# One bias and one store for the two tiles of a Strassen pair's first output chunk

## The chip, the cores and the metric

The kernel runs on one core of a Trainium2 chip. The metric is the time of one execution on the device in microseconds (us), the median of several runs. The core has TensorE (PE in the profile; its weight loads stand apart as PEld), VectorE (DVE), ScalarE (ACT), GpSimd (POOL) and SyncE (SP), which here only issues DMAs. SBUF is the on-chip memory of 128 partitions, PSUM the accumulator that TensorE writes. Engines run their own instruction streams in order and wait for each other on semaphores.

## The reference

For every pair (i, j) with i < j of 16 fields, a field's embedding is multiplied by the pair's own 256 x 256 matrix, the product is taken element by element with the other field's embedding, and a bias is added. The batch is 2048, so 120 pairs give 120 outputs of 2048 x 256 in float32.

```python
row_idx, col_idx = np.triu_indices(NUM_FIELDS, k=1)
p = emb_inputs[:, row_idx]
q = emb_inputs[:, col_idx]
out = jnp.einsum('bpe,pef->bpf', p, weight) * q + bias
```

## The kernel before, in words

The batch is cut into two blocks of 1024 columns (`COLS`), each into two tiles of 512 (`BANK`). A pair in a block is a pair-block, 240 in all. The 256 output features are two chunks `m` of 128 partitions, so a pair-block's output is 2 x 2 pieces of 128 x 512. Float32 precision comes from splitting every operand into a rounded part HI and a rest LO: ACT rounds (the `round_...` functions), POOL or DVE subtracts (the `low_...` functions), and every product is three matmuls (HI·HI, HI·LO, LO·HI).

A pair-block is computed in one of two ways. *Plain*: two halves (one per chunk), each of two quarters (one per tile), each quarter six matmuls of 512 columns; 24 matmuls. DVE multiplies a finished half of 1024 columns with the second field (`multiply`, L911) into the output ring, ACT adds the bias (`add_plain_bias`, L713), and SP stores 512 KB (`store_plain`, L446). *Strassen* (Winograd's form): seven products of three matmuls, 21 in all, with sums of weights on POOL, sums of the field (`t_raw`, four per row) on DVE, and sums of products in PSUM. Its four pieces come at different times: C11 after product 2, C22 after product 7, C12 after product 3, C21 after product 4. Each is a multiplication of 512 columns on DVE (`multiply_part`, L915). C22 also needs an addition first (`multiply_c22`, L930).

The work runs in rows, one for each first field and block (30 rows), and a row in turns, 158 in all. Turns are counted from 0 here, rows too. A turn `a` opens one Strassen pair-block (products 1, 5, 6, 2) and closes the one before, `b` (products 7, 3, 4), with plain work in between. Before the change a turn holds two plain halves, or one with a Strassen in it ("early" in the code). `SHARE` says how many pair-blocks of a row go by Strassen: 135 of 240.

The output ring `staged` has 14 stages of 512 columns, used in a fixed rotation. In each turn C21 and C22 of `b` take two stages, C12 of `b` the third and C11 of `a` the fourth, and then each plain half takes two. `all_stores` works out for each entry which stores must have landed before it is written (`FREED_BY`), and DVE waits for them in `free_stages`.

Before the change C11 gets its own bias of 512 columns (`add_c11_bias`, L718) and store of 256 KB (`store_c11`, L451) early in the turn after the one that opened it. C12 gets its own bias (L722) and store (L455) in that same turn: early in a turn with one half, after the bias of the first plain half in a turn with two. C21 and C22 share one bias (L726) and one store (L459).

The instruction order on each engine is written by hand in the loops `for turn in TURNS`. In a turn with two halves, which matters most below, the orders are these.

- TensorE: product 7 of `b`, 1 of `a`, 3 of `b`, plain half 0, products 5 and 6 of `a`, 4 of `b`, plain half 1, product 2 of `a`. Both halves accumulate in the same PSUM banks (`sums`), so half 1 waits until DVE has multiplied half 0 (`multiplied`, the wait in `plain`). Product 4 waits for DVE's addition for C22 (`c22_added`).
- DVE: `multiply_c22` (first `free_stages`, then the addition, then the multiplication), in a row's first turn a rest of the field sums (`low_t`, L870), `multiply` of half 0, `multiply_c12`, `add_c12` (L948), `multiply_c21`, work for the next row, `multiply` of half 1, `multiply_c11`.
- ACT: bias of the last half of the turn before, copy of product 1 (L701), bias of C11, rounding and the copy of product 5 (L707), bias of half 0, bias of C12, bias of C21 and C22.
- SP: store of the last half before, of C11, weight loads behind a finished plain pair (L425), stores of half 0 and of C12, field loads (L475), weight loads behind a Strassen pair, store of C21 and C22.

Of the kernel before, what the change touches and what calls it, by code (L numbers as in the profile page):

```python
# [68 lines left out]
class Half:  # L69


    def __init__(self, unit, m, banks, h):
        self.unit, self.m, self.banks = unit, m, banks
        self.count = CHUNKS * unit.n + m
        self.h = h
        self.before = None
        self.next = None
        self.strassens = 0


class Turn:


    def __init__(self, n, row, k, length):
        self.n, self.row, self.k, self.length = n, row, k, length
        self.a = self.b = None
        self.halves = []
        self.h = None
        self.h_c11 = None
        self.next = self.prior = None  # L90
        self.opens = False

    @property
    def left(self):
        return self.length - 1 - self.k

# [13 lines left out]
def halves_by_turn(row):  # L110

    pairs = FIELDS - 1 - row_field(row)
    share = SHARE.get(pairs, 0)
    if not share:
        return [(False, CHUNKS)] * pairs
    trail = [(False, CHUNKS)] if row == BLOCKS * ROWS - 1 else []
    while CHUNKS * (pairs - share - len(trail)) < share:
        share -= 1
    halves = CHUNKS * (pairs - share)
    halves -= CHUNKS * len(trail)  # L120
    lead = []
    while halves > 2 * share:
        lead.append((False, CHUNKS))
        halves -= CHUNKS
    counts = [1] * share
    for k in [share - 1, 0] + list(range(share - 2, 0, -1)):
        counts[k] += sum(counts) < halves
    return lead + [(True, c) for c in counts] + trail


def all_turns():
    turns, half = [], 0
    pending, last_in, unit, previous = None, {}, None, None
    plains, strassens, weights = [], [], []
    for row in range(BLOCKS * ROWS):
        blk, i = row // ROWS, row_field(row)
        seconds = second_factors(row)
        plan = halves_by_turn(row)
        first = True
        for k, (with_a, count) in enumerate(plan):  # L140
            turn = Turn(len(turns), row, k, len(plan))
            turn.b = pending
            if with_a:
# [5 lines left out]
                turn.opens, first = first, False  # L149
            else:  # L150
                pending = None
            if turn.b:
                turn.h, turn.h_c11 = half, half + 3
                half += 4
            elif turn.a:
                turn.h_c11 = half
                half += 2
            for _ in range(count):
                m = 0 if unit is None else 1
                if m == 0:  # L160
                    unit = Unit(len(plains), blk, i, seconds.pop(0))
                    plains.append(unit)
                    weights.append(unit)
                banks = SUMS if with_a or m == 1 else len(strassens) % 2
                this = Half(unit, m, banks, half)
                this.before, this.strassens = last_in.get(banks), len(strassens)
                last_in[banks] = this
                if previous:
                    previous.next = this
                previous = this  # L170
                half += 2
                turn.halves.append(this)
                unit.turn = turn.n
                if m == 1:
                    unit = None
# [121 lines left out]
def prepares(turn):  # L297

    return [half.next for half in turn.halves if half.next and half.next.count >= 2]
# [19 lines left out]
def all_stores():  # L319
    counts, holder, freed_by = [0] * STAGES, [None] * STAGES, {}  # L320
    for t in TURNS:
        tiles = [(t.h, 2), (t.h + 2, 1)] if t.b else []
        tiles += [(t.h_c11, 1)] if t.a else []
        for h, length in tiles + [(half.h, 2) for half in t.halves]:
            freed_by[h] = sorted({holder[(h + k) % STAGES] for k in range(length)} - {None})
            counts[h % STAGES] += 1
            for k in range(length):
# [7 lines left out]
def interaction_kernel(nc, xt, wt, bt, out):  # L335
    with ExitStack() as ctx:
# [85 lines left out]
        def _(sp):  # L422
# [26 lines left out]
            def store_c11(s, h):  # L449
                sp.wait_ge(s_biased, 3 * s.n + 1)  # L450
                sp.dma_start(out_cols[:, s.pair, 0, block_tile(s.blk, 0)], one_stage(h)).then_inc(stored[h % STAGES], 16)  # L451

            def store_c12(s, h):
                sp.wait_ge(s_biased, 3 * s.n + 2)
                sp.dma_start(out_cols[:, s.pair, 0, block_tile(s.blk, 1)], one_stage(h)).then_inc(stored[h % STAGES], 16)  # L455

            def store_c2(s, h):
                sp.wait_ge(s_biased, 3 * s.n + 3)
                sp.dma_start(out_cols[:, s.pair, 1, block_cols(s.blk)], two_stages(h)).then_inc(stored[h % STAGES], 16)  # L459
# [32 lines left out]
            for turn in TURNS:  # L492
                a, b = turn.a, turn.b
                if turn.prior:
                    store_plain(turn.prior.halves[-1])
                if b:
                    store_c11(b, turn.prior.h_c11)
                early = len(turn.halves) == 1
                if early and b:
                    store_c12(b, turn.h + 2)  # L500
# [11 lines left out]
                if b:  # L512
                    store_c2(b, turn.h)
            store_plain(TURNS[-1].halves[-1])
# [4 lines left out]
        def _(pe):  # L519
            def plain(turn, half, t):  # L520
# [8 lines left out]
                if turn.k == 0 and half is turn.halves[0]:  # L529
# [61 lines left out]
            def product_3(b):  # L591
                product(C12_BANK[b.n % 2], W_S4, x_part(b, 1, 1), False, True, p3_done)
# [11 lines left out]
            for turn in TURNS:  # L604
                a, b = turn.a, turn.b
                if b:
                    product_7(b)
                if a is None:
                    plain(turn, turn.halves[0], 0)
                    plain(turn, turn.halves[0], 1)  # L610
# [3 lines left out]
                    plain(turn, turn.halves[1], 0)  # L614
                    plain(turn, turn.halves[1], 1)
                    continue
                product_1(turn, a)
                if len(turn.halves) == 2:
                    if b:
                        product_3(b)  # L620
                    plain(turn, turn.halves[0], 0)
                    plain(turn, turn.halves[0], 1)
# [4 lines left out]
                    plain(turn, turn.halves[1], 0)  # L627
                    plain(turn, turn.halves[1], 1)
                else:
# [3 lines left out]
                    plain(turn, turn.halves[0], 0)  # L633
# [3 lines left out]
                    plain(turn, turn.halves[0], 1)  # L637
                product_2(a)

        @block.scalar  # L640
        def _(act):
# [33 lines left out]
            def round_row(row, t):  # L675
                if row >= 2:

                    act.wait_ge(plain_done, LAST_TURN[row - 2].halves[-1].count + 1)
# [37 lines left out]
            def add_c11_bias(s, h):  # L716
                act.wait_ge(s_multiplied, 4 * s.n + 1)
                nc.scalar.activation(one_stage(h), one_stage(h), ACTF.Identity, bias=bias(s, 0)).then_inc(s_biased, 1)  # L718

            def add_c12_bias(s, h):  # L720
                act.wait_ge(s_multiplied, 4 * s.n + 3)
                nc.scalar.activation(one_stage(h), one_stage(h), ACTF.Identity, bias=bias(s, 0)).then_inc(s_biased, 1)  # L722

            def add_c2_bias(s, h):
                act.wait_ge(s_multiplied, 4 * s.n + 4)
                nc.scalar.activation(two_stages(h), two_stages(h), ACTF.Identity, bias=bias(s, 1)).then_inc(s_biased, 1)  # L726

            round_weights(TURNS[0].halves[0])
            round_row(0, 0)
            round_row(0, 1)  # L730
            round_weights(TURNS[0].halves[1])
            for turn in TURNS:
# [5 lines left out]
                if turn.prior:  # L738
                    add_plain_bias(turn.prior.halves[-1])
# [4 lines left out]
                early = len(turn.halves) == 1  # L744
                if early:
                    round_a12(a)
                    copy_p5(a)
                if b:
                    add_c11_bias(b, turn.prior.h_c11)
                if early and b:  # L750
                    add_c12_bias(b, turn.h + 2)
                if coming:
                    round_a11(coming)
                if early and ready:
                    round_weights(ready[-1])
                if a and not early:
                    round_a12(a)
                    copy_p5(a)
                if ready and not early:
# [15 lines left out]
                if not early:  # L775
                    add_plain_bias(turn.halves[0])
                    if b:
                        add_c12_bias(b, turn.h + 2)
# [4 lines left out]
            add_plain_bias(TURNS[-1].halves[-1])  # L783

        @block.gpsimd
        def _(pool):
# [44 lines left out]
            low_weights(TURNS[0].halves[0])  # L831
            low_weights(TURNS[0].halves[1])
            for turn in TURNS:
# [7 lines left out]
                early = len(turn.halves) == 1  # L841
                if early:
# [3 lines left out]
                if ready and early:  # L846
                    low_weights(ready[-1])
                if a and not early:
                    low_a12(a)
                if ready and not early:  # L850
# [9 lines left out]
        def _(dve):  # L860
# [57 lines left out]
            def multiply_c11(s, h):  # L918
                wait_second(s)
# [15 lines left out]
            def multiply_c12(s, h):  # L935
                free_stages(h)
# [87 lines left out]
```

## Time and profile before

| | us |
|---|---|
| median of three runs (1237.3 to 1237.46) | 1237.42 |
| the profiled execution | 1236.77 |
| its span, first to last instruction | 1235.0 |
| PE busy (99%), 5375 matmuls | 1223.6 |
| PEld busy (82%) | 1008.7 |
| ACT busy (83%) | 1023.5 |
| DVE busy (79%) | 974.5 |
| POOL busy (64%) | 788.8 |

In the slices of the page TensorE's busy digit is 9 in all but the last, and its granted clock is at full speed throughout. The DMA engines are 82% busy on average, at 288 GB/s, nearly all of it on the one queue that SP feeds. The busy time of a matmul group is modelled at its end, so the distance from the start of one group to the start of the next is the better measure of what it takes.

### The profile page before, as it was taken

To read this page: it belongs to the slowest core of one execution; us is meant where nothing else is said; L and a number is where in the kernel's file an instruction comes from. 1 tells how busy PE (TensorE), PEld (TensorE's weight loads), DVE (VectorE), ACT (ScalarE), POOL (GpSimd) and SP (SyncE) were. 2 spreads that over 40 slices of the span, in tenths; PEclk is the share of its full clock that TensorE was granted. 3 is DMA by queue.
4 is the path that set the end of the run, shared out by engine and by line. 5 is a ranking of instruction groups with operands and counts; after the bars stand their busy time and mean duration, and the time that the engine had idled before them with its cause. 6 is when DMAs were issued, how large, how long until landed. Compare 5 with 4: busy or idle time off the path is not lost.

```text
span 1235.0 us, 18996 instructions
## 1 busy us (share of the span) xinstructions
PE 1223.6 (99%) x5375; PEld 1008.7 (82%) x5375; DVE 974.5 (79%) x1257; ACT 1023.5 (83%) x1784; POOL 788.8 (64%) x1294
## 2 busy tenths in 40 slices
PE   9999999999999999999999999999999999999998
PEld 7878888888888888888878788888888888888886
DVE  5688898887878787786767789888888787878765
ACT  5678898888888888887867788898888888888886
POOL 2266776767767676766623766766766676767662
PEclk9999999999999999999999999999999999999999
DMA  8968987787777888879988788886987778798885
GB/s 318 332 228 292 316 306 278 283 291 278 279 263 257 281 280 298 299 267 347 369 324 291 232 290 318 303 296 240 320 285 254 271 266 296 253 309 296 292 304 221
DMA packets 144311, 355.81 MB, mean 288 GB/s; under 512 B 15952, under 2 KB 16080, under 8 KB 144208
## 3 DMA queue, kind: packets, MB, share of 16 engines
q1 hardware_dynamic: 144208, 354.61, 81.8%
q8 instruction: 44, 0.72, 0.2%
q14 instruction: 59, 0.48, 0.1%
HBM read 102.88 MB, written 251.66 MB: 287 GB/s over the span
## 4 chain that ended last, share of the span: by engine, by line
PE 96%; DVE 1%; ACT 1%; DMA 0%; issue 0%; SPq 0%; ACTq 0%; DVEq 0%
PE parts L543 52%; PE sums L534 40%; PE parts L534 5%; DVE x_split L864 1%; DVE staged L911 1%; ACT x_split L686 1%; DMA fields<-xt 0%; ACT staged L713 0%; ACT w_plain L649 0%; SPq L480 0%; SPq L425 0%; DVEq L907 0%; ACTq L685 0%; ACTq L648 0%
## 5 line engine op out<-in xcount | busy, mean ns | idle before, releaser
L534 PE MATMUL sums<-x_split,w_plain 128*128 128x512 f32 x2244 | 556.9, 389 | 2.4 <-DVE staged L911 2.1
L534 PEld LDWEIGHTS sums<-x_split,w_plain 128*128 128x128 f32 x2244 | 420.6, 188 | 91.7 <-issue 4.5
L543 PE MATMUL parts<-t_split,w_strassen 128*128 128x512 f32 x1620 | 428.6, 389 | 0.0
L915 DVE TENSOR_TENSOR staged<-parts,fields 128x512 f32<-128x512 f32 x540 | 360.6, 684 | 8.6 <-DMA out<-staged 4.0
L543 PEld LDWEIGHTS parts<-t_split,w_strassen 128*128 128x128 f32 x1620 | 304.1, 188 | 63.1
L911 DVE TENSOR_TENSOR staged<-sums,fields 128x1024 f32<-128x1024 f32 x187 | 228.7, 1223 | 150.5 <-PE sums L534 148.9
L713 ACT ACTIVATE staged<-staged,biases 128x1024 f32<-128x1024 f32 x210 | 241.9, 1152 | 100.7 <-DVE staged L911 100.6
L543 PE MATMUL parts<-x_split,w_strassen 128*128 128x512 f32 x1215 | 319.6, 389 | 0.0
L543 PEld LDWEIGHTS parts<-x_split,w_strassen 128*128 128x128 f32 x1215 | 228.0, 188 | 47.4
L789 POOL TENSOR_TENSOR w_plain<-raw,w_plain 128x256 fp32r<-128x256 f32 x210 | 157.3, 749 | 151.1 <-ACT w_plain L649 150.9
L822 POOL TENSOR_TENSOR w_strassen<-raw,w_strassen 128x384 fp32r<-128x384 f32 x135 | 152.0, 1126 | 157.6 <-ACT w_strassen L668 157.2
L726 ACT ACTIVATE staged<-staged,biases 128x1024 f32<-128x1024 f32 x135 | 155.2, 1150 | 34.8 <-DVE staged L915 34.8
L948 DVE TENSOR_TENSOR parts<-parts,p 128x512 f32<-128x512 f32 x135 | 93.6, 693 | 58.3 <-PE parts L543 57.8
L811 POOL TENSOR_TENSOR w_strassen<-raw,w_strassen 128x128 fp32r<-128x128 f32 x135 | 66.7, 494 | 109.7 <-ACT w_strassen L655 109.5
L707 ACT COPY p<-parts 128x512 f32<-128x512 f32 x135 | 79.0, 585 | 39.4 <-PE parts L543 35.0
L816 POOL TENSOR_TENSOR w_strassen<-s_raw,w_strassen 128x256 fp32r<-128x256 f32 x135 | 102.0, 756 | 1.3
L722 ACT ACTIVATE staged<-staged,biases 128x512 f32<-128x512 f32 x135 | 96.3, 713 | 3.4 <-DVE staged L915 2.6
L718 ACT ACTIVATE staged<-staged,biases 128x512 f32<-128x512 f32 x135 | 97.7, 724 | 0.0
L649 ACT CAST w_plain<-raw 128x256 fp32r<-128x256 f32 x210 | 84.5, 402 | 13.5 <-PE parts L534 6.3
L930 DVE TENSOR_TENSOR parts<-parts,p 128x512 f32<-128x512 f32 x135 | 93.1, 689 | 0.0
L864 DVE TENSOR_TENSOR x_split<-fields,x_split 128x1024 fp32r<-128x1024 f32 x60 | 80.2, 1348 | 7.5 <-ACT x_split L686 7.1
L701 ACT COPY parts<-parts 128x512 f32<-128x512 f32 x135 | 78.0, 577 | 0.0
(25 smaller groups left out, 971.5 us busy)
## 6 DMA issues: line engine op xcount, KB each, us to landing
out<-staged SPq DMA_DIRECT2D x345, 512.0 KB, 4.5
out<-staged SPq DMA_DIRECT2D x270, 256.0 KB, 3.4
raw<-wt SPq DMA_DIRECT2D x240, 256.0 KB, 4.1
fields<-xt SPq DMA_DIRECT2D x136, 256.0 KB, 5.1
fields<-xt SPq DMA_DIRECT2D x3, 1024.0 KB, 9.9
fields<-xt SPq DMA_DIRECT2D x2, 512.0 KB, 5.3
biases<-bt SPq DMA_DIRECT2D x1, 120.0 KB, 8.1
```

Of the source, the lines that this page charges most:

```text
L534: mm = pe.matmul(bank, w_plain[:, w, m, PLAIN_BLOCK[m][c]], x_split[:, turn.row % 2, x, c, tile(t)], start=(c == 0 and w == HI and x == HI ...
L543: mm = pe.matmul(parts[:, bank], w_strassen[:, w, weights], samples(x), start=(opens and w == HI and x == HI), stop=(closes and w == LO), ...
L713: nc.scalar.activation(two_stages(half.h), two_stages(half.h), ACTF.Identity, bias=bias(half.unit, half.m)).then_inc(biased, 1)
L718: nc.scalar.activation(one_stage(h), one_stage(h), ACTF.Identity, bias=bias(s, 0)).then_inc(s_biased, 1)
L722: nc.scalar.activation(one_stage(h), one_stage(h), ACTF.Identity, bias=bias(s, 0)).then_inc(s_biased, 1)
L726: nc.scalar.activation(two_stages(h), two_stages(h), ACTF.Identity, bias=bias(s, 1)).then_inc(s_biased, 1)
L789: nc.gpsimd.tensor_tensor(w_plain[:, LO, half.m], raw_of(half.unit)[:, half.m::2], w_plain[:, HI, half.m].bitcast(F32), ALU.subtract).then ...
L816: nc.gpsimd.tensor_tensor(w_strassen[:, LO, W_S1:W_S2 + 1], s_raw[:], w_strassen[:, HI, W_S1:W_S2 + 1].bitcast(F32), ALU.subtract).then_in ...
L822: nc.gpsimd.tensor_tensor(w_strassen[:, LO, W_A12:W_S4 + 1], raw_of(s)[:, A12:A11 + 1], w_strassen[:, HI, W_A12:W_S4 + 1].bitcast(F32), AL ...
L911: nc.vector.tensor_tensor(two_stages(half.h), done, fields[:, place(*second_key(u)), m], ALU.mult).then_inc(multiplied, 1)
L915: nc.vector.tensor_tensor(one_stage(h), parts[:, bank], fields[:, place(*second_key(s)), m, tile(t)], ALU.mult).then_inc(s_multiplied, 1)
L948: nc.vector.tensor_tensor(parts[:, C12_BANK[s.n % 2]], parts[:, CHAIN[s.n % 2]], p5[:], ALU.add).then_inc(c12_added, 1)
```

## The change

C11 and C12 of a Strassen pair-block take two neighbouring stages. They are written one turn apart, C11 at the end of the turn that opens the pair and C12 in the next, and then get one bias of 1024 columns and one store of 512 KB, at the place where C12 had its own. The wait for the two stages stands before C11 is written. Plain work is now counted in quarters, so a turn can hold four, two or one of them, and a half can end in a later turn than it began. One more pair-block goes by Strassen: in the last row, whose ten Strassen turns now hold 2, 2, 2, 1, 1, 1, 1, 2, 2 and 2 quarters instead of nine turns with eight times one half and once two; a last turn of one whole plain pair stands at the end as before. In turns of one quarter the products have another order. `early` is now a property of a turn: one or two quarters. Product 3 gets a wait for the first field's rest where its pair opened a row.

```diff
     @property
+    def early(self):
+        return 0 < len(self.quarters) <= 2
...
-    halves = CHUNKS * (pairs - share)
-    halves -= CHUNKS * len(trail)
+    quarters = 4 * (pairs - share - len(trail))
+    if quarters < 2 * share:
+
+        twos = quarters - share
+        counts = [2] * (twos // 2) + [1] * (share - twos) + [2] * (twos - twos // 2)
+        return [(True, c) for c in counts] + trail
...
             turn.b = pending
+            if turn.b:
+                turn.h_m1 = staged
+                staged += 2
             if with_a:
...
+                turn.h_m0 = staged
+                staged += 2
...
-        tiles = [(t.h, 2), (t.h + 2, 1)] if t.b else []
-        tiles += [(t.h_c11, 1)] if t.a else []
-        for h, length in tiles + [(half.h, 2) for half in t.halves]:
-            freed_by[h] = sorted({holder[(h + k) % STAGES] for k in range(length)} - {None})
+        tiles = [t.h_m1] if t.b else []
+        tiles += [t.h_m0] if t.a else []
+        for h in tiles + [half.h for half in t.ended]:
+            freed_by[h] = sorted({holder[h % STAGES], holder[(h + 1) % STAGES]} - {None})
...
+            def store_strassen(s, m, h):
+                sp.wait_ge(s_biased, CHUNKS * s.n + m + 1)
+                sp.dma_start(out_cols[:, s.pair, m, block_cols(s.blk)], two_stages(h)).then_inc(stored[h % STAGES], 16)
...
-                if turn.prior:
-                    store_plain(turn.prior.halves[-1])
-                if b:
-                    store_c11(b, turn.prior.h_c11)
-                early = len(turn.halves) == 1
-                if early and b:
-                    store_c12(b, turn.h + 2)
+                if turn.prior and turn.prior.ended:
+                    store_plain(turn.prior.ended[-1])
+                if turn.early and b:
+                    store_strassen(b, 0, turn.prior.h_m0)
...
-                if not early:
-                    store_plain(turn.halves[0])
-                    if b:
-                        store_c12(b, turn.h + 2)
+                if len(turn.ended) == 2:
+                    store_plain(turn.ended[0])
+                if not turn.early and b:
+                    store_strassen(b, 0, turn.prior.h_m0)
...
             def product_3(b):
+                turn = TURNS[b.turn - 1]
+                if turn.opens:
+                    pe.wait_ge(x_lo_ready, TILES * (turn.row + 1))
...
+                else:
+                    product_1(turn, a)
+                    if b:
+                        product_7(b)
+                    product_5(a)
+                    if b:
+                        product_3(b)
+                    product_6(a)
+                    if b:
+                        product_4(b)
+                    plain(turn, *quarters[0])
+                    product_2(a)
...
+            def add_strassen_bias(s, m, h):
+
+                act.wait_ge(s_multiplied, 4 * s.n + 3 + m)
+                nc.scalar.activation(two_stages(h), two_stages(h), ACTF.Identity, bias=bias(s, m)).then_inc(s_biased, 1)
...
-                if not early:
-                    add_plain_bias(turn.halves[0])
-                    if b:
-                        add_c12_bias(b, turn.h + 2)
+                if len(turn.ended) == 2:
+                    add_plain_bias(turn.ended[0])
+                if not turn.early and b:
+                    add_strassen_bias(b, 0, turn.prior.h_m0)
                 if b:
-                    add_c2_bias(b, turn.h)
+                    add_strassen_bias(b, 1, turn.h_m1)
...
             def multiply_c12(s, h):
-                free_stages(h)
                 dve.wait_ge(p3_done, s.n + 1)
-                multiply_part(s, C12_BANK[s.n % 2], 0, 1, h)
+                multiply_part(s, C12_BANK[s.n % 2], 0, 1, h + 1)
...
                 if a:
-                    multiply_c11(a, turn.h_c11)
+                    multiply_c11(a, turn.h_m0)
```

## Rows read from the trace of the kernel before

**Rows 1.** The page's first part: busy time of TensorE, share, instructions.

```profile
PE 1223.6 (99%) x5375; PEld 1008.7 (82%) x5375; DVE 974.5 (79%) x1257; ACT 1023.5 (83%) x1784; POOL 788.8 (64%) x1294
```

**Rows 2.** Table by stretches: stretch, its length, busy us (count) per engine, clock, DMA.

```profile
80.00:120.00 40.00, 40.00 (x178) 32.95 (x177) 35.28 (x46) 31.04 (x56) 26.49 (x40) 1.00 0.82 279
```

**Rows 3.** Longest wait of TensorE: engine, line, releaser, total us, times, longest.

```profile
PE sums L534 <- DVE staged L911: 2.1, 2, 1.3
```

**Rows 4.** The page's groups: line, engine, shapes, count; busy us, mean ns; idle before.

```profile
L726 ACT ACTIVATE staged<-staged,biases 128x1024 f32<-128x1024 f32 x135 | 155.2, 1150 | 34.8 <-DVE staged L915 34.8
...
L722 ACT ACTIVATE staged<-staged,biases 128x512 f32<-128x512 f32 x135 | 96.3, 713 | 3.4 <-DVE staged L915 2.6
L718 ACT ACTIVATE staged<-staged,biases 128x512 f32<-128x512 f32 x135 | 97.7, 724 | 0.0
```

**Rows 5.** Timeline of turn 13: start us, length us, engine, line, operation.

```profile
90.69 0.71 ACT L722 ACTIVATE staged<-staged,biases 128x512 f32<-128x512 f32 x1
90.81 0.33 SPq L446 DMA_DIRECT2D out<-staged  x1
...
91.43 0.33 SPq L455 DMA_DIRECT2D out<-staged  x1
91.81 0.65 SPq L425 DMA_DIRECT2D raw<-wt  x1
...
92.39 2.88 PE L534 MATMUL sums<-x_split,w_plain 128*128 128x512 f32 x12
92.45 0.69 DVE L930 TENSOR_TENSOR parts<-parts,p 128x512 f32<-128x512 f32 x1
92.49 0.65 SPq L459 DMA_DIRECT2D out<-staged  x1
...
93.18 0.69 DVE L915 TENSOR_TENSOR staged<-parts,fields 128x512 f32<-128x512 f32 x1
...
94.85 0.69 DVE L870 TENSOR_TENSOR t_split<-t_raw,t_split 128x512 fp32r<-128x512 f32 x1 [0.98 <-ACT t_split L695]
95.11 2.20 PE L543 MATMUL parts<-t_split,w_strassen 128*128 128x512 f32 x9
...
95.46 1.22 DVE L911 TENSOR_TENSOR staged<-sums,fields 128x1024 f32<-128x1024 f32 x1
...
97.16 2.88 PE L534 MATMUL sums<-x_split,w_plain 128*128 128x512 f32 x12
```

**Rows 6.** Line view: landings of the DMAs at 90.81, 91.43, 91.81, 92.49, in order.

```profile
DMA to landing us min/median/max: 2.7/2.7/2.7
...
DMA to landing us min/median/max: 3.1/3.1/3.1
...
DMA to landing us min/median/max: 4.0/4.0/4.0
...
DMA to landing us min/median/max: 4.7/4.7/4.7
```

**Rows 7.** Timeline: a plain half that waited for DVE's multiplication of the one before.

```profile
680.30 1.23 DVE L911 TENSOR_TENSOR staged<-sums,fields 128x1024 f32<-128x1024 f32 x1 [0.65 <-PE sums L534]
...
681.67 2.97 PE L534 MATMUL sums<-x_split,w_plain 128*128 128x512 f32 x12 [0.83 <-DVE staged L911]
```

**Rows 8.** Timeline of turns 13 and 14: the next late store, and the work after it.

```profile
100.09 0.71 ACT L722 ACTIVATE staged<-staged,biases 128x512 f32<-128x512 f32 x1
...
107.36 2.88 PE L534 MATMUL sums<-x_split,w_plain 128*128 128x512 f32 x12
```

**Rows 9.** Timeline of a turn with one half: its start, and the copy of product 1.

```profile
1203.82 0.84 PE L543 MATMUL parts<-t_split,w_strassen 128*128 128x512 f32 x3
...
1205.76 0.58 ACT L701 COPY parts<-parts 128x512 f32<-128x512 f32 x1
```

**Rows 10.** Timeline of the end: the last two stores.

```profile
1229.29 0.33 SPq L459 DMA_DIRECT2D out<-staged  x1
...
1231.71 0.33 SPq L446 DMA_DIRECT2D out<-staged  x1
```

More of the change, by code:

```diff
@@ L86, in __init__ @@
         self.a = self.b = None
[L87 to L89 removed]
+        self.quarters = []
+        self.begun, self.ended = [], []
+        self.h_m0 = None
+        self.h_m1 = None
         self.next = self.prior = None
@@ L137, in all_turns @@
         seconds = second_factors(row)
-        plan = halves_by_turn(row)
-        first = True
+        plan = quarters_by_turn(row)
+        first, quarter = True, 0
         for k, (with_a, count) in enumerate(plan):
@@ L149, in all_turns @@
                 turn.opens, first = first, False
+                turn.h_m0 = staged
+                staged += 2
             else:
                 pending = None
[L152 to L157, printed above, removed]
-            for _ in range(count):
[L159 to L175, printed above, removed]
+            for _ in range(count):
+                m, t = quarter // TILES % CHUNKS, quarter % TILES
+                if t == 0:
+                    if m == 0:
+                        unit = Unit(len(plains), blk, i, seconds.pop(0))
+                        plains.append(unit)
+                        weights.append(unit)
+                    banks = SUMS if with_a or m == 1 else len(strassens) % 2
+                    half = Half(unit, m, banks)
+                    half.before, half.strassens = last_in.get(banks), len(strassens)
+                    half.opens = quarter == 0
+                    last_in[banks] = half
+                    if previous:
+                        previous.next = half
+                    previous = half
+                    turn.begun.append(half)
+                turn.quarters.append((half, t))
+                if t == TILES - 1:
+                    half.h = staged
+                    staged += 2
+                    turn.ended.append(half)
+                    unit.turn = turn.n
+                quarter += 1
             if turns:
@@ L297, in prepares @@
 def prepares(turn):
-    return [half.next for half in turn.halves if half.next and half.next.count >= 2]
+    return [half.next for half in turn.begun if half.next and half.next.count >= 2]
 def has_t(row):
@@ L512, in _ @@
                 if b:
-                    store_c2(b, turn.h)
-            store_plain(TURNS[-1].halves[-1])
+                    store_strassen(b, 1, turn.h_m1)
+            store_plain(TURNS[-1].ended[-1])
             for h in range(STAGES):
@@ L528, in plain @@
                         pe.wait_ge(s_multiplied, 4 * (half.strassens - 1))
-                if turn.k == 0 and half is turn.halves[0]:
+                if half.opens:
                     pe.wait_ge(x_lo_ready, TILES * turn.row + t + 1)
@@ L632, in _ @@
                     product_5(a)
-                    plain(turn, turn.halves[0], 0)
+                    plain(turn, *quarters[0])
                     product_6(a)
@@ L676, in round_row @@
                 if row >= 2:
-                    act.wait_ge(plain_done, LAST_TURN[row - 2].halves[-1].count + 1)
+                    act.wait_ge(plain_done, LAST_TURN[row - 2].ended[-1].count + 1)
                     if row - 2 in LAST_STRASSEN:
@@ L737, in _ @@
                     round_weights(ready[0])
-                if turn.prior:
-                    add_plain_bias(turn.prior.halves[-1])
+                if turn.prior and turn.prior.ended:
+                    add_plain_bias(turn.prior.ended[-1])
                 if a:
@@ L840, in _ @@
                     sum_s1_s3_s2(coming)
-                early = len(turn.halves) == 1
-                if early:
+                if turn.early:
                     low_a12(a)
@@ L845, in _ @@
                     low_a11(coming)
-                if ready and early:
+                if ready and turn.early:
                     low_weights(ready[-1])
-                if a and not early:
+                if a and not turn.early:
                     low_a12(a)
-                if ready and not early:
+                if ready and not turn.early:
                     low_weights(ready[-1])
@@ L987, in _ @@
                 if b:
-                    multiply_c21(b, turn.h)
-                if not early:
+                    multiply_c21(b, turn.h_m1)
+                if not turn.early:
                     prepare_row(turn)
@@ L992, in _ @@
                     low_t(turn.row + 1, T1)
-                multiply(turn.halves[-1])
+                if turn.ended:
+                    multiply(turn.ended[-1])
                 if a:
-                    multiply_c11(a, turn.h_c11)
+                    multiply_c11(a, turn.h_m0)
                 prepare_row_late(turn)
```

141 lines of the change are left out of this document (65 added, 76 removed).

## The prediction, made before the changed kernel was run

> **What bounds the kernel now.** I read the page's busy times first: TensorE is busy 99% of the span [rows 1]. Then the table by stretches: from 80 us on, TensorE is busy for all 40.00 us of a 40 us stretch, at a granted clock of 1.00, while ACT, DVE and the DMAs have room [rows 2]; the stretches up to 600 us, and from 720 to 1200 us, read the same. Twelve matmuls take 95.11 - 92.39 = 2.72 us from the start of one group to the next [rows 5], so one takes 0.227 us. Then the list of waits: the largest that TensorE has on another engine is 2.1 us in two pieces, behind DVE's multiplication of a plain half [rows 3]. So time taken from ACT or from the DMAs buys nothing by itself. The time changes by what TensorE executes, by a wait that newly reaches it, and by the two ends. The last question is then put to the timeline: for each of ACT's, DVE's and SP's instructions that the change moves, how far is it from TensorE?
>
> **One more Strassen pair-block.** 24 matmuls become 21: 3 x 0.227 = 0.68 us less, all of it on the path.
>
> **One bias for two.** 135 x (0.713 + 0.724) = 194 us of ACT become 136 x 1.150 = 156 us [rows 4]. ACT loses 38 us. No row shows TensorE held by ACT's biases, so I cost this at nothing. What covers it is TensorE's full timeline. The stores of 256 KB go from 270 to none, those of 512 KB rise by 134; the bytes stay the same.
>
> **The ring: where a store moves towards its reader.** This is the term that decides. Before, the two stages of C22 in a turn with two plain halves, after another two such turns, were held by C11 of two turns ago, stored early in the turn before, and by C12 of the turn before that. Now they are held by a C1 (C11 and C12 together) whose second half comes in the turn before, behind plain half 0, and whose bias and store stand at that turn's very end. Count the ring in entries of two stages, seven in all. A turn with two halves takes four: C2, C1, half 0, half 1. So the C2 of turn n takes the place of the C1 opened in turn n - 2, seven entries earlier, which is completed in turn n - 1. Going through the plan, this holds where turns n - 2 and n - 1 are both Strassen turns with two halves: turns 13 to 17, and 92 to 96 in the second block. In all other turns the store that frees an entry is issued at least 6 us before its reader.
>
> In turn 13 (rows 5 show it before the change) the bias of C12 starts at 90.69. DVE's chain before it is held by plain half 0 and sums for the next row and does not get shorter, so the joint bias starts there too, takes 1.15 us instead of 0.71, and the store follows 0.03 us later as in [rows 5], at 91.87. The reader, the addition for C22 (L930), stood at 92.45, just 0.6 us later. A store of 512 KB takes 2.7 us here with nothing ahead of it [rows 6].
>
> When does C1 land? The four DMAs before land at 90.81 + 2.7 = 93.5, 91.43 + 3.1 = 94.5, 91.81 + 4.0 = 95.8 and 92.49 + 4.7 = 97.2 [rows 5, 6]: one behind the other. The last, 512 KB, comes 1.4 us after the one ahead of it; C12's 256 KB came 1.0 after the plain half. Lower bound for C1: 91.87 + 2.7 = 94.6, as if it were alone. Upper bound: 97.2, behind everything. Behind the plain half by 1.4 it would be 94.9; C12's landing with 256 KB more at that rate (0.7) gives 95.2. The row nearest to it is the plain half's store in the same place, so I take the queue position and the middle, 95.05: 3.2 us after its issue.
>
> The Trainium skill, "DMA: Bandwidth & Descriptors", section "Anatomy of one DMA", fits a DMA as about 2.0 us fixed plus its bytes at 436 GB/s; that fit is for the GpSimd path, and for 512 KB it would be an estimate of 3.2 us even without a queue. The plain half's 2.7 us disagrees with that, and the measurement decides for the lower bound. By the row alone the four sites below would cost 3.2 us together, by the page's fit 5.2.
>
> What is queued behind the waiting DVE: the addition, C22's multiplication 0.73 us later, the rest of a field sum (L870, only in a row's first turn, about 0.6), the multiplication of half 0 (0.6 after that began, 1.22 long), then TensorE's plain half 1, which started 0.14 us after such a multiplication ended in [rows 7]. With 0.1 for the hand-over from the DMA that is 0.1 + 0.73 + 0.6 + 0.61 + 1.22 + 0.14 = 3.40 us from landing to TensorE [rows 5, 7]. TensorE wanted half 1 at 97.16. So the wait is 95.05 + 3.40 - 97.16 = 1.29 us; with the bounds, 0.8 and 3.4. Product 4 needs only the addition (95.9) and stood at 96.47, so it is not late at the middle value.
>
> The same pattern stands three more times, in turns 16, 92 and 95, which also open a row: the bias of C12 starts at 121.41, 700.18 and 730.88, and half 1 6.46 to 6.47 us later, as in turn 13. The four cost 4 x 1.29 = 5.2 us, bounds 3.2 and 13.8. TensorE has no idle time behind them in which to make it up.
>
> Turns 14 and 93: C12's bias at 100.09 gives a landing at 100.09 + 1.15 + 0.03 + 3.2 = 104.5; without the field sum the chain is 2.8, so half 1 could start at 107.3, and it stood at 107.36 [rows 8], now 1.29 later still. Nothing. Turns 15 and 94 issue earlier against their reader, and 17 and 96 have one half, where product 4 and the half come later against the landing: nothing, up to 0.6 each if the DMAs are slow.
>
> **Quarter turns.** Four turns of 27 matmuls (6.1 us) in the last row. Product 6 comes 2.72 us after the turn's start instead of 4.08, and needs ACT's copy of product 1. In a turn with one half that copy ended 1205.76 + 0.58 - 1203.82 = 2.52 after the start [rows 9]. The cover is 0.2 us, in the two of the four that follow the end of a half. Bounds: nothing, and 0.95 each if the copy falls behind by one more bias of 1.15; I take 0.2 in all, by the row.
>
> **The end.** The joint bias puts the last C2 store 0.45 us later, to 1229.74 instead of 1229.29 [rows 10]; the last store's bias waits for DVE anyway. Between them stay 2.0 us for 512 KB that took 1.4 in the queue. Bounds 0 and 0.7 (the 256 KB that come later); I take 0.2. The start is unchanged.
>
> **Sum.** -0.68 + 5.16 + 0.2 + 0.2 = +4.9 us. The profiled execution took 1236.77, so 1241.7 by its own time; the median of the runs lies 0.65 above it, so 1242.3.
>
> **Rivals.**
> The ring wait is hidden (not slower). C1 would have to land by 97.16 - 3.40 = 93.76, 1.9 us after its issue, or DVE's chain be shorter than its rows. For it: DVE has idle time in each turn, and the gaps between its instructions may close when it is behind. Against: 2.7 us for the same size at the same place. Then -0.68 + 0.4 remains: 1237.1. Chance 18%.
>
> The landing is late. C1 shares the queue with the weights and the C2 store issued 0.3 to 1.1 us behind it, and lands with them at 97.2: 4 x 3.44 = 13.8 instead of 5.2 us, 1250.9. For it: field loads and weights are interleaved with stores all along. Against: the four landings in rows 6 keep their order of issue. Chance 9%.
>
> ACT's 38 us reach the path. It would take a wait on ACT behind TensorE's; the most that could go is the 2.1 us of [rows 3], which stand before the first joint bias of their row and wait for DVE. With -0.68 that is 1234.6 at best. Chance 3%.
>
> **How the numbers follow.** The forecast has 70%; its own range is 1239.5 to 1246, from the four waits at 0.8 to 2.0 us and up to 1 us more in the quarter turns and at the end. About 0.2%, 2.5 us, is what a measurement of this kernel can tell from no change. Faster: the third rival, 3%. Same: the first, 18%, and the lowest part of the forecast, 3%. Slower: the rest, 76%. The range from 1236.8 to 1248.5 leaves out the third rival, most of the second and a little of the first.
>
> **What would show it.** Right: DVE's L930 addition idle for some 2.5 to 3 us on an out store in turns 13, 16, 92 and 95, and TensorE's plain half 1 there waiting about 1.3 us for DVE's multiplication; TensorE's waits on DVE's multiplication going from 2.1 to about 7 us; matmuls 5372; ACT's busy time some 38 us less. Wrong: TensorE without these waits (the first rival), waits above 2.5 us each (the second), or waits in turns 14 and 17 or in the quarter turns that I cost at almost nothing.

## The result, and the profile after

The changed kernel took 1244.58 us (median of four runs, 1243.81 to 1245.24) against 1237.44 for the kernel before, 7.1 us more; the ratio is 1.0058, with an interval of 1.0046 to 1.0070. It is slower, as forecast, and 2.3 us above the forecast of 1242.3. The profiled execution took 1243.81 with a span of 1242.0, 7.0 more than before.

The first part of the page after, which answers to [rows 1]:

```profile
PE 1224.5 (99%) x5372; PEld 1007.7 (81%) x5372; DVE 978.1 (79%) x1261; ACT 1003.8 (81%) x1653; POOL 795.8 (64%) x1300
```

TensorE runs three matmuls less. ACT's busy time falls by 20 us, while its groups of Strassen biases fall by 39: from 97.7 + 96.3 + 155.2 before to 310.1 (272 of 1150 ns). Instructions of ACT that follow closely overlap a little, and the page counts overlapped time once: the bias of C1 and that of C2 at 90.61 below take 2.18 us together, less than twice 1.15. None of the 20 us shows in the time. The next rows are waits of the changed kernel, which answer to [rows 3] (engine, line, releaser, total us, times, longest):

```profile
DVE parts L947 <- DMA out<-staged: 10.4, 5, 2.6
PE sums L537 <- DVE staged L927: 8.1, 7, 1.5
PEld parts L546 <- ACT parts L724: 0.8, 2, 0.4
```

DVE's addition for C22 (L947 now) waits five times for a store; before, DVE waited for stores at other writes (5.8 us in five pieces), but never there. TensorE's wait for DVE's multiplication of a plain half has gone from 2.1 us in two pieces to 8.1 in seven. Turn 13 after the change, from the timeline, to be read beside [rows 5] (start us, length us, engine, line):

```profile
90.61 2.18 ACT L742 ACTIVATE staged<-staged,biases 128x1024 f32<-128x1024 f32 x2
...
91.77 0.34 SPq L465 DMA_DIRECT2D out<-staged  x1
...
92.31 2.88 PE L537 MATMUL sums<-x_split,w_plain 128*128 128x512 f32 x12
...
94.99 0.70 DVE L947 TENSOR_TENSOR parts<-parts,p 128x512 f32<-128x512 f32 x1 [2.54 <-DMA out<-staged]
95.03 2.20 PE L546 MATMUL parts<-t_split,w_strassen 128*128 128x512 f32 x9
...
95.72 0.69 DVE L931 TENSOR_TENSOR staged<-parts,fields 128x512 f32<-128x512 f32 x1
...
95.86 1.02 POOL L839 TENSOR_TENSOR w_strassen<-raw,w_strassen 128x384 fp32r<-128x384 f32 x1
...
96.33 1.10 DVE L886 TENSOR_TENSOR t_split<-t_raw,t_split 128x512 fp32r<-128x512 f32 x1
...
97.36 1.21 DVE L927 TENSOR_TENSOR staged<-sums,fields 128x1024 f32<-128x1024 f32 x1
...
98.71 2.98 PE L537 MATMUL sums<-x_split,w_plain 128*128 128x512 f32 x12 [1.48 <-DVE staged L927]
```

The joint store of C1 is issued at 91.77, DVE's addition starts 3.2 us later, at 94.99, after 2.54 us of idle time, and TensorE's plain half 1 starts at 98.71. Its nine matmuls before began at 95.03 and need 2.04 us, so it is 1.64 us late. The twelve matmuls after it took 0.11 us more than the usual 2.72, so the site costs 1.75. The other three sites, from the timeline:

```profile
127.41 0.70 DVE L947 TENSOR_TENSOR parts<-parts,p 128x512 f32<-128x512 f32 x1 [2.54 <-DMA out<-staged]
...
131.11 3.00 PE L537 MATMUL sums<-x_split,w_plain 128*128 128x512 f32 x12 [1.47 <-DVE staged L927]
...
708.28 0.70 DVE L947 TENSOR_TENSOR parts<-parts,p 128x512 f32<-128x512 f32 x1 [2.56 <-DMA out<-staged]
...
711.98 3.00 PE L537 MATMUL sums<-x_split,w_plain 128*128 128x512 f32 x12 [1.48 <-DVE staged L927]
...
740.76 0.70 DVE L947 TENSOR_TENSOR parts<-parts,p 128x512 f32<-128x512 f32 x1 [2.52 <-DMA out<-staged]
...
744.49 3.01 PE L537 MATMUL sums<-x_split,w_plain 128*128 128x512 f32 x12 [1.47 <-DVE staged L927]
```

These are turns 16, 92 and 95, with the same waits within 0.04 us. Four times 1.75 is 7.0 us. The fifth wait of DVE is in turn 14, 0.26 us, and reaches nothing. Less the three matmuls (0.68), plus 0.57 us of small waits named below, the sum is 6.89. From the first group into `sums` to the last group of the kernel TensorE's timeline is 1214.70 us before and 1221.66 after, 6.96 more; the 0.07 us between are smaller pieces.

### The profile page after: what moved, and what is told of

Its sections match the earlier page's. It is cut to its first block, busy times and chain, and to the rows that moved or that the text cites. A ratio compares the mean times of both kernels' runs of the same rounds, so it can differ in the third digit from the quotient of the medians.

```text
span 1242.0 us, 18506 instructions
## 1 busy us (share of the span) xinstructions
PE 1224.5 (99%) x5372; PEld 1007.7 (81%) x5372; DVE 978.1 (79%) x1261; ACT 1003.8 (81%) x1653; POOL 795.8 (64%) x1300
## 2 busy tenths in 40 slices
DMA packets 124867, 355.77 MB, mean 286 GB/s; under 512 B 13792, under 2 KB 13920, under 8 KB 124768
## 4 chain that ended last, share of the span: by engine, by line
PE 91%; DVE 4%; ACT 2%; issue 1%; DMA 1%; DVEq 0%; SPq 0%; ACTq 0%
PE parts L546 50%; PE sums L537 37%; PE parts L537 5%; DVE staged L927 2%; DMA out<-staged 1%; DVE x_split L880 1%; ACT x_split L709 1%; DVE staged L931 0%; DMA fields<-xt 0%; ACT staged L742 0%; DVE parts L947 0%; ACT staged L736 0%; DVE t_raw L893 0%; ACT t_split L718 0%; ACT w_plain L672 0%
## 5 line engine op out<-in xcount | busy, mean ns | idle before, releaser
L537 PEld LDWEIGHTS sums<-x_split,w_plain 128*128 128x128 f32 x2220 | 415.8, 188 | 98.1 <-POOL w_plain L806 7.5
L742 ACT ACTIVATE staged<-staged,biases 128x1024 f32<-128x1024 f32 x272 | 310.1, 1150 | 43.6 <-DVE staged L931 42.4
L736 ACT ACTIVATE staged<-staged,biases 128x1024 f32<-128x1024 f32 x208 | 239.5, 1151 | 98.2 <-DVE staged L927 97.8
L806 POOL TENSOR_TENSOR w_plain<-raw,w_plain 128x256 fp32r<-128x256 f32 x208 | 157.3, 756 | 162.6 <-ACT w_plain L672 162.4
L839 POOL TENSOR_TENSOR w_strassen<-raw,w_strassen 128x384 fp32r<-128x384 f32 x136 | 151.8, 1116 | 160.8 <-ACT w_strassen L691 160.4
L828 POOL TENSOR_TENSOR w_strassen<-raw,w_strassen 128x128 fp32r<-128x128 f32 x136 | 71.8, 528 | 93.9 <-ACT w_strassen L678 92.6
L947 DVE TENSOR_TENSOR parts<-parts,p 128x512 f32<-128x512 f32 x136 | 93.9, 690 | 12.3 <-DMA out<-staged 10.4
L845 POOL TENSOR_TENSOR w_strassen<-raw,w_strassen 128x128 fp32r<-128x128 f32 x136 | 72.8, 536 | 6.3 <-ACT w_strassen L696 6.3
L817 POOL TENSOR_TENSOR s_raw<-s_raw,raw 128x128 f32<-128x128 f32 x136 | 76.3, 561 | 0.0
```

The lines of the kernel that those rows point to most:

```text
L537: mm = pe.matmul(bank, w_plain[:, w, m, PLAIN_BLOCK[m][c]], x_split[:, turn.row % 2, x, c, tile(t)], start=(c == 0 and w == HI and x == HI ...
L736: nc.scalar.activation(two_stages(half.h), two_stages(half.h), ACTF.Identity, bias=bias(half.unit, half.m)).then_inc(biased, 1)
L806: nc.gpsimd.tensor_tensor(w_plain[:, LO, half.m], raw_of(half.unit)[:, half.m::2], w_plain[:, HI, half.m].bitcast(F32), ALU.subtract).then ...
L839: nc.gpsimd.tensor_tensor(w_strassen[:, LO, W_A12:W_S4 + 1], raw_of(s)[:, A12:A11 + 1], w_strassen[:, HI, W_A12:W_S4 + 1].bitcast(F32), AL ...
L947: nc.vector.tensor_tensor(parts[:, C22_BANK], parts[:, CHAIN[s.n % 2]], p5[:], ALU.add).then_inc(c22_added, 1)
```

## The experiments

The theory: TensorE is late at four places because C2's two stages are freed by the joint store, issued a moment before, and DVE's chain from its addition to TensorE's half 1 is 3.7 us long. The main rival: the joint bias and store cost the time by their size and place on ACT, SP and the DMAs.

**1. Another ring order.** Only stage numbers change, and with them the stores that a write waits for.

```diff
-                turn.h_m0 = staged
-                staged += 2
...
+            if with_a:
+                turn.h_m0 = staged
+                staged += 2
...
-        tiles = [t.h_m1] if t.b else []
+        tiles = ([t.h_m1] if t.b else []) + [half.h for half in t.ended]
         tiles += [t.h_m0] if t.a else []
-        for h in tiles + [half.h for half in t.ended]:
+        for h in tiles:
```

> The changed kernel with one thing different: in each turn the two stages of C1 are taken from the ring after those of the plain halves instead of before them. Every instruction, its size and its order on every engine stay; only stage numbers and the stores that a write waits for differ. C2 of turn n then takes the place of half 0 of turn n - 2 in the ten late places. Theory (the loss is the ring wait at turns 13, 16, 92, 95): the four waits of 2.54 us on an out store and the four waits of TensorE of 1.48 us go, 4 x 1.75 = 7.0 us come back, 1237.4 or slightly below (1236.8 to 1238). Rival (the loss is the joint bias or the joint store itself, by their place and size on ACT, SP and the DMAs): nothing moves, 1244 to 1245.

Measured: 1238.74 us against 1237.65 for the kernel before beside it, ratio 1.0009 (1.0000 to 1.0018). The rival falls: with the same instructions in the same order, about 6 of the 7 us come back. Turn 13 there:

```profile
92.82 0.69 DVE L948 TENSOR_TENSOR parts<-parts,p 128x512 f32<-128x512 f32 x1
...
95.00 0.61 ACT L719 CAST t_split<-t_raw 128x512 fp32r<-128x512 f32 x1
...
95.64 0.69 DVE L887 TENSOR_TENSOR t_split<-t_raw,t_split 128x512 fp32r<-128x512 f32 x1 [1.41 <-ACT t_split L719]
...
96.25 1.22 DVE L928 TENSOR_TENSOR staged<-sums,fields 128x1024 f32<-128x1024 f32 x1
...
97.61 2.74 PE L538 MATMUL sums<-x_split,w_plain 128*128 128x512 f32 x11
```

The addition has no wait behind it, and half 1 starts 4.85 us after half 0 (92.76), against 4.77 in [rows 5]. The time stays above the 1236.8 to 1238 that the theory gave, and the trace shows two places.

The first is at the same four sites. The joint bias makes ACT's rounding of the field sum T3 (L719) later, so DVE's rest of that sum waits 1.41 us for it instead of the 0.98 of [rows 5], and half 1 comes 0.1 us late. With a slower group behind each of these stops that is 0.19 us a site, 0.75 in all. In the changed kernel the longer ring wait covers it.

The second is product 6 (a row of the waits, and the timeline of the turn after one with two halves):

```profile
PEld parts L547 <- ACT parts L725: 1.3, 4, 0.4
```

```profile
255.99 0.58 ACT L725 COPY parts<-parts 128x512 f32<-128x512 f32 x1
...
256.62 1.23 PEld L547 LDWEIGHTS parts<-t_split,w_strassen 128*128 128x128 f32 x6 [0.41 <-ACT parts L725]
```

Product 6 waits there for ACT's copy of product 1. At the end of a turn with two halves ACT now has two biases of 1.15 us in a row where it had 0.71 and 1.14, so everything behind them on ACT is 0.44 later. TensorE loses 0.57 us by it in two such turns, here and in the changed kernel alike.

**2. Stores apart, on the same ring.** C11 and C12 get back their own biases and stores (the functions of the kernel before), in the changed kernel's neighbouring stages.

```diff
-                    store_strassen(b, 0, turn.prior.h_m0)
+                    store_c12(b, turn.prior.h_m0 + 1)
...
-                    add_strassen_bias(b, 0, turn.prior.h_m0)
+                    add_c12_bias(b, turn.prior.h_m0 + 1)
```

> The ring, the 136 pair-blocks and the turns of the changed kernel, but C11 and C12 again with a bias of 512 and a store of 256 KB each, at the places where the kernel before had them, in the two neighbouring stages. Theory: C2 of turn 13 still waits for C12's store, only now issued about 0.4 us earlier and landing about 3.1 us later, so the four waits shrink by 0.4 to 0.6 us each: 2 us less than the changed kernel, 1242 to 1243. Rival (the joint bias and store cost the time): all of it comes back, 1237.

Measured: 1241.01 us, ratio 1.0025 (1.0015 to 1.0035), 1 us below what the theory gave. Turn 13:

```profile
92.43 0.33 SPq L470 DMA_DIRECT2D out<-staged  x1
...
95.65 0.70 DVE L967 TENSOR_TENSOR parts<-parts,p 128x512 f32<-128x512 f32 x1 [2.12 <-issue]
...
97.00 0.72 DVE L906 TENSOR_TENSOR t_split<-t_raw,t_split 128x512 fp32r<-128x512 f32 x1
...
99.00 1.16 PE L548 MATMUL sums<-x_split,w_plain 128*128 128x512 f32 x4 [0.69 <-DVE staged L947]
```

The store at 92.43 is C12's, and DVE starts 3.2 us behind it as in the changed kernel. The wait stays, with the stores as small as before, so neither the joint bias nor the joint store makes it; the ring's rotation does. Half 1 is 0.85 us late instead of 1.64, for two reasons. The addition's idle time falls from 2.54 to 2.12, about the 0.44 us by which the bias is shorter. And the field sum's rest took 0.72 us instead of 1.10, which the expectation had not counted; nor had it counted that product 6 no longer waits for ACT's copy.

**3. The field sum behind half 0.**

```diff
-                if turn.k == 0 and has_t(turn.row):
+                opens_late = turn.n in (13, 16, 92, 95)
+                if turn.k == 0 and has_t(turn.row) and not opens_late:
                     low_t(turn.row, T3)
...
                     multiply(turn.ended[0])
+                    if opens_late:
+                        low_t(turn.row, T3)
```

> The changed kernel, but in turns 13, 16, 92 and 95 DVE works out the rest of the field sum T3 after the multiplication of plain half 0 instead of before it. Theory (TensorE waits for a chain on DVE: landing, addition, multiplication, field sum, half 0): the chain gets shorter by the 1.03 us from the field sum's start to that of half 0, so the four waits go from 1.63 to 0.6 us: 4.1 us less than the changed kernel, 1240 to 1241. Rival (TensorE waits for the store itself or for product 4): nothing moves, 1244 to 1245.

Measured: 1240.99 us, ratio 1.0027 (1.0018 to 1.0037).

```profile
96.03 0.70 DVE L947 TENSOR_TENSOR parts<-parts,p 128x512 f32<-128x512 f32 x1 [2.58 <-DMA out<-staged]
...
97.38 1.21 DVE L927 TENSOR_TENSOR staged<-sums,fields 128x1024 f32<-128x1024 f32 x1
...
98.73 1.39 PE L537 MATMUL sums<-x_split,w_plain 128*128 128x512 f32 x5 [0.50 <-POOL w_plain L806]
```

DVE waits for the store as long as ever, 2.58 us, and TensorE's lateness falls to 0.62 to 0.68 at the four sites, as the theory gave. From the addition's start to TensorE it is 2.70 us here and 3.72 in the changed kernel. So TensorE waits for the chain on DVE and not for the store itself. The row names GpSimd as the releaser; by the semaphores of the code it is DVE's multiplication, which ended 0.14 us before, as in [rows 7].

**4. GpSimd later.**

```diff
+                if turn.n in (13, 16, 92, 95):
+                    pool.wait_ge(multiplied, turn.ended[0].count + 1)
                 if a and not turn.early:
                     low_a12(a)
```

> The changed kernel, but in turns 13, 16, 92 and 95 GpSimd waits for DVE's multiplication of plain half 0 before it takes the rests of the weights (L839, L806). In the changed kernel the field sum's rest took 1.08 to 1.11 us there beside these, against 0.69 alone in the kernel before, which the prediction had used. Theory (DVE and GpSimd hold each other up there): the field sum takes 0.7 us, the four waits shrink by 0.4 each, 1.6 us less than the changed kernel, 1242.5 to 1243.3. Rival (it is slow for another reason, the DMAs or the PSUM): it stays at 1.1 us and the time at 1244 to 1245.

Measured: 1243.24 us, ratio 1.0045 (1.0033 to 1.0058).

```profile
97.73 0.68 DVE L888 TENSOR_TENSOR t_split<-t_raw,t_split 128x512 fp32r<-128x512 f32 x1
...
98.33 1.22 DVE L929 TENSOR_TENSOR staged<-sums,fields 128x1024 f32<-128x1024 f32 x1
...
99.63 1.02 POOL L839 TENSOR_TENSOR w_strassen<-raw,w_strassen 128x384 fp32r<-128x384 f32 x1 [2.33 <-DVE staged L929]
99.69 0.47 PE L537 MATMUL sums<-x_split,w_plain 128*128 128x512 f32 x1 [1.07 <-DVE staged L929]
```

With GpSimd's instruction moved behind it, the field sum's rest takes 0.68 us and half 1 is 1.21 to 1.24 us late instead of 1.64. The part of the lateness that the prediction missed is this instruction of GpSimd beside DVE's.

**5. C12 early, and both repairs.** C12, the joint bias and the joint store stand early in every Strassen turn, first with the changed kernel's ring, then with that of the first experiment too.

```diff
-                if turn.early and b:
+                if a and b:
                     store_strassen(b, 0, turn.prior.h_m0)
...
-                    if b:
-                        add_strassen_bias(b, 0, turn.prior.h_m0)
+                if a and b:
+                    add_strassen_bias(b, 0, turn.prior.h_m0)
                 if coming:
...
-                    if turn.early:
+                    if a:
                         multiply_c12(b, turn.prior.h_m0)
```

> The changed kernel with its own ring, but in every turn that opens a Strassen pair C12 is multiplied right behind C22, and the joint bias and the joint store stand where C11's stood before, early in the turn; so also in turns with two plain halves. Theory: the store that C2 of turns 13 to 17 and 92 to 96 waits for is issued some 5 us earlier, the four waits go, and so do the small waits of TensorE for ACT's copy of product 1 after such turns (four of about 0.15 us in the kernel with the other ring order); 7.0 us and a little more come back, 1236.9 to 1238. Rival (the loss hangs on the ring's rotation or on the joint store as such, not on when that store is issued): 1242 to 1245.

> The changed kernel with both repairs, C1 behind the plain halves in the ring and C12 with the joint bias and store early in every Strassen turn. Theory: neither leaves a wait for the other to take away, so the time is that of the fifth experiment within 0.3 us, 1236.9 to 1238, and the best of these kernels. Rival (the two act on different waits): 0.5 us or more below each alone.

Measured: 1242.34 us (ratio 1.0040, 1.0027 to 1.0053) and 1242.57 (1.0043, 1.0029 to 1.0056). The theory's level was missed in both, and the first of them lies where the rival had it (1242 to 1245); that the second repair adds nothing to the first held. From the timeline of the first of them, turns 12 and 13:

```profile
86.37 1.15 ACT L742 ACTIVATE staged<-staged,biases 128x1024 f32<-128x1024 f32 x1 [2.23 <-DVE staged L931]
...
88.64 0.70 DVE L964 TENSOR_TENSOR parts<-parts,p 128x512 f32<-128x512 f32 x1 [1.17 <-ACT p L730]
...
92.47 1.21 DVE L927 TENSOR_TENSOR staged<-sums,fields 128x1024 f32<-128x1024 f32 x1
...
93.79 3.00 PE L537 MATMUL sums<-x_split,w_plain 128*128 128x512 f32 x12 [0.48 <-issue]
```

Yet it is not for the rival's reason: DVE's waits for a store at this addition are gone, so an earlier issue does take them away. In their place ACT, in order, waits 2.23 us at the joint bias for C12, the copy of product 5 behind it is late, DVE's `add_c12` waits 1.17 us for that copy, and DVE multiplies the last half of turn 12 at 92.47 instead of 90.04 as in the changed kernel. Half 0 of turn 13 is then 0.65 us late and half 1 another 0.30, and much the same at the other three places; with the slower groups behind these stops that is some 1.15 us a place. Turns 15 and 94 lose 0.35 us each. A bias behind the copy of product 5 might avoid this; no run shows it.

**6. 135 pair-blocks.** The ring of the first experiment without the extra Strassen pair-block and its quarter turns.

```diff
-    while 4 * (pairs - share - len(trail)) < share:
+    while 4 * (pairs - share - len(trail)) < 2 * share:
```

> The kernel of the first experiment (C1 behind the plain halves in the ring), with 135 pair-blocks by Strassen instead of 136, so without turns of one quarter. Theory: three matmuls more and nothing else on the path: 0.7 us above the first experiment, 1239 to 1240. Rival (the four turns of one quarter cost more than the pair-block saves): below the first experiment, 1238 or less.

Measured: 1238.92 us, ratio 1.0012 (1.0003 to 1.0021) against 1.0009 (1.0000 to 1.0018) for the first experiment. That is just under the 1239 that was expected, and not the rival's 1238 or less; the intervals overlap, so the times do not settle 0.7 us. On TensorE's own timeline, from the first group into `sums` to the last group of the kernel, it is 1216.52 us against 1215.64, 0.88 more: the quarter turns cost less than the pair-block saves.

**7. The pair-block alone.** The plan in quarters and 136 pair-blocks, with C11 and C12 as in the kernel before in ring, biases and stores.

```diff
             if turn.b:
-                turn.h_m1 = staged
-                staged += 2
+                turn.h_m1, turn.h_c11 = staged, staged + 3
+                staged += 4
```

> The other part of the change alone: plan in quarters and 136 pair-blocks by Strassen, but C11 and C12 with own biases, own stores and the ring of the kernel before. Theory: three matmuls less, no ring wait: 0.7 us below the kernel before, 1236.7 to 1237.2. Rival (the joint bias pays on ACT): above the kernel of the fifth experiment by more than 0.5 us; rival (quarter turns cost): above the kernel before.

Measured: 1237.16 us against 1237.51, ratio 0.9996 (0.9987 to 1.0005): as the theory gave, within noise of the kernel before, and the lowest of all kernels here. On TensorE's timeline it is 1214.04 us against 1214.70, 0.66 less, which is the three matmuls. Its row of TensorE's waits reads as in [rows 3]:

```profile
PE sums L548 <- DVE staged L947: 2.1, 2, 1.2
```

On this timeline it is 1.60 us below the first experiment, which differs from it by the joint bias and store and their ring alone and has no ring wait either. So joining them buys nothing even without the four ring waits, and costs 1.6 us: 0.75 at the four sites and 0.57 at product 6, both behind ACT as shown above, and the rest in pieces of 0.1 or less whose cause was not followed. No version that joins them beat the kernel before.

## Why the prediction was right, and where it was not

- *What bounds the kernel.* It held: ACT's 20 us less and 13% fewer DMA packets (124867 against 144311) bought no time. The 38 us less of ACT that were forecast are in its groups' own times (39); its busy time counts overlapped time once and fell by less. The stores of 512 KB rose by 135, from 345 to 480, one more than the prediction has.
- *Three matmuls, 0.68 us.* Experiment 7 shows 0.66 on TensorE's timeline.
- *The ring wait, its place.* The four turns named, and no others, had TensorE late behind DVE's multiplication. Experiment 1 takes the four away by stage numbers alone.
- *The ring wait, its size.* 1.29 us a site was forecast, 1.75 measured; this term of the sum was mis-sized by 4 x 0.46 = 1.8 us, most of the distance between forecast and time. The landing was right: the store at 91.77, DVE at 94.99, 3.2 us as assumed. The chain behind it was not: 3.30 us forecast from DVE's start to TensorE (3.40 with the hand-over), 3.72 measured. The field sum's rest was priced at the 0.6 us of [rows 5], where GpSimd happened to do nothing; 2.5 us of waiting moved it beside GpSimd's L839, and from its start to that of half 0 it was 1.03. Experiment 4 gives the 0.4 back. The other 0.11 is the first group after a stop of TensorE, which is slower than 2.72 us; [rows 7] had a hint of it in the 2.97 instead of 2.88.
- *Product 4 and turns 14, 15 and 17: nothing.* It held; turn 14's addition waited 0.26 us and TensorE was on time.
- *The bias on ACT at nothing.* A miss, of 0.57 us: the joint bias in a turn with two halves puts the next turn's copy of product 1 so late that product 6 waits for it. The prediction looked at what the bias delays on SP and DVE, and not at ACT's own queue behind it. By the same queue the bias also delays T3's rounding, 0.19 us a site in experiment 1; here the ring wait hides that.
- *Quarter turns and the end, 0.2 us each.* The quarter turns cost nothing that the timeline shows, and the end 0.1: from the last group's start to the end of the span it is 8.82 us against 8.74.
- *The sum.* 0.3 us too much in the last two, 0.6 too little on ACT and 1.8 too little at the sites; together that is the 2.1 us between the forecast of +4.9 and the +7.0 of the span. That the time came out inside the range rests on the bounds kept for the landing, though it was the chain that differed.

Of the rivals, the hidden wait and the late landing fall with the traces. The time that ACT saved did not reach the path; what reached it is that some of ACT's instructions come later, as above.

## What to carry to other kernels

When two results that are ready at different times are put into one buffer with one store, the buffer is held from the first to the last of them: go through the ring and ask who takes that place next, and how long before it the store is now issued. The price is not the wait of the engine that meets it but what its in-order queue delays, measured against the bound engine's own need. Where a wait shifts an engine's instructions, price them at what they cost beside their new neighbours, not at the row of a quiet moment; and a ring's order is free to change, so try that first.

## What the runs showed of the hardware

DVE's subtraction of two SBUF operands (128x512, L886) and GpSimd's of two SBUF operands hold each other up. Of DVE's 88 instances in the changed kernel, the 23 with no GpSimd instruction beside them took 0.68 us each; the other 65 took 0.68 to 1.26. In turn 13 it started at 96.33 while L839 ran until 96.88, and took 1.10; in experiment 4, alone, 0.68. GpSimd's next instruction (L806), 0.74 us at the median, took 1.14 there. The Trainium skill, "SBUF — State Buffer", section "SBUF: two separate sides", says that DVE and GpSimd share a pair of ports as an exclusive lock, and that a DVE operation with two SBUF inputs contends for it with a GpSimd operation that reads SBUF, the later one being blocked until the first ends. The trace agrees: 96.88 - 96.33 = 0.55 us of the 1.10 passed until L839 ended, and 0.55 after it; in all 16 instances that began while an L839 ran, 0.55 us were left when it ended.

A store of 512 KB behind another one of 512 KB issued 1.04 us earlier let its reader start 3.2 us after its issue, and one of 256 KB in its place 3.2 as well (experiment 2): here the smaller store did not let its reader start sooner after the issue.
